# Linear attention pipeline: a new order of ScalarE's moves and of TensorE's products

## Time and profile before

| what | value |
|---|---|
| time, median of 3 runs | 2787.95 us (2787.81 to 2790.35) |
| the profiled execution's own time | 2791.28 us |
| its span in the trace | 2789.5 us |
| mean granted TensorE clock over the span | 0.89 |
| TensorE matmuls busy over the span | 2246.0 us (81%) |
| ScalarE busy over the span | 1388.1 us (50%) |

### The profile page before, as it was taken

The page is one execution under the profiler, slowest core; times in us unless marked ns, Lnnn a source line. Parts: engine busy times, 40 slices in busy tenths (PEclk is TensorE's granted clock), DMA queues, the critical chain, the costliest instruction groups (busy, mean ns, idle before and its releaser), DMA issues. The chain is left out here.

```text
span 2789.5 us, 42839 instructions
## 1 busy us (share of the span) xinstructions
PE 2246.0 (81%) x15196; PEld 1529.7 (55%) x15196; DVE 1768.2 (63%) x4423; ACT 1388.1 (50%) x3630; POOL 718.1 (26%) x472
## 2 busy tenths in 40 slices
PE   5888887987988797897555888777776988689977
PEld 4666664663654464564335776243423766466647
DVE  5555555875964794794655664338355999447863
ACT  3444444763864584683621224554554765316750
POOL 0000001641640461461022431000010878041000
PEclk8999999989999998999767989798987999778986
DMA  1000002000100210110102320000001221100010
GB/s 54 13 13 13 13 1 73 21 20 19 24 17 5 81 25 12 24 28 4 47 9 54 74 53 18 11 11 3 6 11 33 87 72 53 64 10 1 2 64 16
DMA packets 79044, 80.94 MB, mean 29 GB/s; under 512 B 28624, under 2 KB 63952, under 8 KB 77808
## 3 DMA queue, kind: packets, MB, share of 16 engines
q1 hardware_dynamic: 78832, 78.19, 9.8%
HBM read 53.94 MB, written 8.52 MB: 22 GB/s over the span
## 5 line engine op out<-in xcount | busy, mean ns | idle before, releaser
L1016 ACT ACTIVATE window_s<-window_s,window_soft 128x128 f32<-128x128 f32 x512 | 197.8, 394 | 5.0 <-DVE window_soft L1179 5.0
L1094 POOL TENSOR_TENSOR window_pa<-window_pa,window_pb 128x1024 f32<-128x1024 f32 x64 | 151.5, 2366 | 152.3 <-DVE window_pb L1161 152.3
L1086 POOL TENSOR_TENSOR window_s<-window_s,window_soft 128x512 f32<-128x512 f32 x128 | 133.0, 1040 | 218.6 <-DVE window_soft L1116 218.4
L1179 DVE CUSTOM_DVE_ANT_0 window_s<-ps,window_mask,window_nrn 128x128 f32<-128x128 f32 x512 | 148.7, 347 | 46.7 <-PE ps L861 29.9
L3129 DVE TENSOR_TENSOR_SCAN mamba_bx<-ps,mamba_ab 128x256 f32<-128x256 f32 x256 | 154.6, 670 | 18.9 <-PE ps L2915 18.9
L824 PE MATMUL ps<-window_wa,window_sh 128*128 128x512 f32 x256 | 132.4, 643 | 41.6 <-DVE window_pb L1161 28.9
L417 PE MATMUL ps<-linattn_h,linattn_wb 128*128 128x512 f32 x192 | 107.5, 647 | 55.2 <-ACT linattn_h L494 55.2
L3299 ACT ACTIVATE rope_p<-ps,rope_mx 128x128 f32<-128x128 f32 (+1 forms) x256 | 104.3, 419 | 53.1 <-DVE rope_mx L3353 53.1
L2912 PE MATMUL ps<-mamba_m,mamba_xt 128*128 128x129 f32 x512 | 102.8, 283 | 29.6 <-ACT mamba_m L2987 20.6
L582 POOL TENSOR_TENSOR linattn_y<-linattn_y,linattn_wa 128x512 f32<-128x512 f32 x24 | 28.3, 1179 | 374.6 <-DVE linattn_xn L621 374.6
L83 PE MATMUL ps<-x,consts 128*128 128x512 f32 x120 | 78.4, 814 | 46.1 <-PEq L53 40.5
(11 more groups left out here) (607 smaller groups left out, 6243.3 us busy)
## 6 DMA issues: line engine op xcount, KB each, us to landing
mamba_cbr<-mamba_c SPq DMA_DIRECT2D x32, 512.0 KB, 3.6
window_vs<-window_vt SPq DMA_DIRECT2D x64, 128.0 KB, 2.3
delta_xi<-delta_x SPq DMA_DIRECT2D x16, 512.0 KB, 5.1
switch_w<-in_switch_w SPq DMA_DIRECT2D x4, 2048.0 KB, 10.0
window_wa<-in_window_wa SPq DMA_DIRECT2D x4, 1152.0 KB, 6.8
linattn_wb<-in_linattn_wb SPq DMA_DIRECT2D x6, 513.0 KB, 3.6
window_wb<-in_window_wb SPq DMA_DIRECT2D x4, 537.5 KB, 7.7
window_sh<-y SPq DMA_DIRECT2D x16, 128.0 KB, 2.2
```

The source lines that it names most:

```text
L1016: a = nc.scalar.activation(s[:, k % 2, e, c, :], s[:, k % 2, e, c, :], ACT.Exp, scale=-1.0, bias=soft[:, k % 2, e, 1, c:c + 1], accum_out= ...
L1086: nc.gpsimd.tensor_tensor(s[:, k % 2, e], s[:, k % 2, e], soft[:, k % 2, e, 3, :].unsqueeze(2).to_broadcast([P, QC, P]), ALU.mult)\
L1094: nc.gpsimd.tensor_tensor(own, own, pb[:, :, :, :].rearrange("p a h d -> p (a h d)"), ALU.add)\
L1179: v = nc.vector.tensor_tensor_reduce(s[:, k % 2, e, c, :], K.ps[:, B_S + e, toks(c, P)], mask[:, k % 2, :], nrn[:, k % 4, h:h + 1], 3e38, ...
```

```diff
--- before.py
+++ after.py
@@ -443,23 +443,22 @@
                     turn_queries(s - 1)
                 if m:
                     turn(1, s - 2)
-                    hidden(s - 2, 0)
                 if a:
                     queries(s)
+                    keys(s)
+                if m:
+                    hidden(s - 2, 0)
+                if b:
+                    contexts(s - 1)
                 if m:
                     hidden(s - 2, 1)
                 if b:
-                    contexts(s - 1)
-                if a:
-                    keys(s)
+                    weigh(s - 1)
                 if m:
                     hidden(s - 2, 2)
-                if b:
-                    weigh(s - 1)
+                    hidden(s - 2, 3)
                 if a:
                     project_values(s)
-                if m:
-                    hidden(s - 2, 3)
                 if b:
                     project(s - 1)
                 if s == N + 1:
@@ -547,30 +546,29 @@
                 a, b, m = s < N, 1 <= s <= N, s >= 2
                 if a:
                     move_h(0, s)
-                if s + 1 < NJ:
-                    first_rstd(s + 1)
-                if s + 1 < N:
-                    rstd(0, s + 1)
                 if b:
                     move_keys(s - 1)
                     move_queries(s - 1)
                 if m:
                     move_h(1, s - 2)
-                    leaky(s - 2, 0)
+                if s + 1 < NJ:
+                    first_rstd(s + 1)
+                if s + 1 < N:
+                    rstd(0, s + 1)
                 if a:
                     query_exps(s)
                 if m:
+                    leaky(s - 2, 0)
                     leaky(s - 2, 1)
+                if b:
+                    scale_weights(s - 1)
                 if a:
                     key_exps(s)
                 if m:
                     leaky(s - 2, 2)
-                if b:
-                    scale_weights(s - 1)
+                    leaky(s - 2, 3)
                 if a:
                     move_values(s)
-                if m:
-                    leaky(s - 2, 3)
                 if b:
                     rstd(1, s - 1)
 
```

## The result

| | before | after |
|---|---|---|
| time, median | 2789.04 us (4 runs, 2787.81 to 2790.35) | 2715.74 us (4 runs, 2713.40 to 2718.09) |
| the profiled execution's own time | 2791.28 us | 2716.01 us |
| its span | 2789.5 us | 2714.2 us |
| last product of the stage starts at | 448.5 us | 375.3 us |
| steady step of the stage | 16.66 us; of steps 5 to 22 ten are longer (17.13 to 17.57) | 13.87 us, all 20 from step 4 on |

The ratio after to before is 0.9737, 95% interval 0.972 to 0.9754: 73 us less. The stage's last product starts 73.2 us earlier, and the two spans differ by 75.3 us. So the gain lies in the stage; the 2 us behind it are no more than the runs of one kernel differ among themselves (2787.81 to 2790.35, 2713.40 to 2718.09). A step's length is here the distance between the starts of the queries of two successive pairs, and step n the one that ends with the queries of pair n.

The account below looks back on a forecast made before the run. TensorE was taken to bound the linear attention stage, nearly all its idle time being one wait per step. 2788 - 51, with small terms either way, gave 2737 us, range 2728 to 2753.

Parts of the forecast that it names:

- The mechanism: Linear attention steps: queries and keys run before the first hidden product, and the MLP input's move, without rstd between, ends before them.
- 22 x 2.33 = 51 us: TensorE's idle time before the first hidden product goes from the 22 steps 2 to 23, 2.33 us each.
- The clock: Rival: a stage without gaps held at granted clock 0.81, some 67 us more, ending at 2804 us; slower given 0.03.
- The early steps: First steps of the stage: VectorE's statistics wait for an rstd behind the moves, which may cost 1 to 3 us.
- The last leaky activation: Late in a step, behind the key exponentials, it ends just before the output products; a miss costs up to 0.3 us a step.

## Why the time fell further than predicted

The main cause of the 73 us is that one wait per step is gone: TensorE stood before the first hidden product until ScalarE had moved the MLP's input. Its waits for that move, 24 of them, fell from 55.2 us in all to 1.8, and the steady step from 16.66 to 13.87 us. The prediction named this cause and was wrong in the size: it said 2737 us, 2728 to 2753, and 2715.74 was measured. A step's length is the distance between the starts of the queries of successive pairs, and step n is the one that ends with the queries of pair n. Point by point:

**The mechanism: right.** It was said that queries and keys, which need only the attention input, would cover the time, and that the MLP input's move would end earlier without the rstd (the reciprocal standard deviation, for which ScalarE waits for VectorE) in between. Both parts work and both are needed: with ScalarE's moves first alone the kernel took 2744.25 us and a step 15.30; with the rstd put back in front of the moves in the changed kernel, 2737.72 us and 14.78. In the changed kernel the move ends 1.55 us after the second transposes' start (before: 2.91); 1.75 was forecast.

**The term "22 x 2.33 = 51 us": undersized, by about 8 us in steps 5 to 22.** It was said that each of the 22 full steps would lose the 2.33 us that the timeline prints as TensorE's idle time ahead of the first hidden product. That column counts from the printed end of the transposes (0.63 us after their start). From start to start the distance fell from 2.96 to 0.46, so 2.50. The Trainium skill, Perfetto Trace Analysis, on the Tensor Engine Instruction, says that the end of a matmul in the trace is estimated and not observed; this trace agrees: in the changed kernel the group of transposes printed with 0.63 us has the next products start 0.46 us after its own start. Besides, three groups of products each took 0.1 us longer before. The first hidden product's share of the step was 0.96 us and is 0.86; the projection's was 1.00 and is 0.90; the output products' was 3.66 and is 3.57. In the last two the weight load had come too late to start under the product ahead. The timeline of the kernel before has:

```profile
217.18 0.97 PEld L406 LDWEIGHTS ps<-linattn_cw,linattn_qt 128*128 128x128 f32 x8 [0.68 <-ACT linattn_cw L532]
217.19 1.16 PE L406 MATMUL ps<-linattn_cw,linattn_qt 128*128 128x128 f32 x8
...
218.16 0.30 PEld L426 LDWEIGHTS ps<-linattn_wb,linattn_hid 128*128 128x128 f32 x2
218.18 0.36 PE L426 MATMUL ps<-linattn_wb,linattn_hid 128*128 128x128 f32 x1
```

and that of the changed kernel:

```profile
222.38 0.97 PEld L406 LDWEIGHTS ps<-linattn_cw,linattn_qt 128*128 128x128 f32 x8
222.49 1.06 PE L406 MATMUL ps<-linattn_cw,linattn_qt 128*128 128x128 f32 x8
...
223.28 0.30 PEld L426 LDWEIGHTS ps<-linattn_wb,linattn_hid 128*128 128x128 f32 x2
223.39 0.39 PE L426 MATMUL ps<-linattn_wb,linattn_hid 128*128 128x128 f32 x2
```

The load starts 0.11 us ahead of its product instead of 0.01 to 0.02. That the late load makes the 0.1 us is read from these rows; no run changed it alone. The Trainium skill, TensorE: Matmul & The Clock Gate, on what each phase is for, says that weight loads are pulled ahead of products in flight; the rows agree, for loads whose operand is ready in time. Together 2.50 + 0.29 = 2.79 us a step, the measured 16.66 - 13.87.

**The clock: missed, 7.4 us in the steady steps.** The prediction used TensorE's clock only as a danger, for a stage without gaps: 0.81 in an early stretch, 2804 us if it lasted. It went the other way, and the sum had no term for it. Before, ten of 18 steps took 17.13 to 17.57 instead of 16.66 us, because in five places, each on the border of two steps, the first products after the wait ran at half speed. The granted clock from 50 to 370 us was 0.96 and is 1.00 in the changed kernel, and from 52 to 68 us, the early stretch, 0.81 and 1.00. Three products put into the wait of the kernel before, with the wait itself kept, took all ten long steps away and made that kernel 6.5 us faster. Why only five of 18 equal waits were followed by slow products stays open. The Trainium skill, TensorE: Matmul & The Clock Gate, on what is actually happening, says that an idle TensorE falls to 1.2 GHz and a busy one gets 2.4; the trace agrees, with 1.87 against 0.96 us for the same product.

**The early steps: sign wrong.** It was said that VectorE's statistics, waiting for an rstd that stands behind the moves, may cost 1 to 3 us. Steps 2 to 4 shrank by 14.4 us together, against 7.0 in the sum. Of these, 10.6 came with the moves first alone. In these steps VectorE has the stage's first LayerNorm to do besides, and ScalarE's rstd stood waiting for it with the keys' move behind. The kernel before:

```profile
35.20 0.30 ACT L484 ACTIVATE linattn_rs<-linattn_mv,consts 128x4 f32<-128x4 f32 x1 [2.50 <-DVE linattn_mv L613]
...
35.64 0.58 ACT L520 ACTIVATE linattn_kt<-ps 128x512 f32<-128x512 f32 x1
...
36.27 1.16 PE L392 MATMUL ps<-linattn_kt,linattn_vt 128*128 128x128 f32 x8 [3.68 <-ACT linattn_kt L520]
```

In the changed kernel the keys' move starts at 31.04 and the contexts at 33.07. The rstd of the first LayerNorm starts at 31.99 where it was at 32.16; counted from the stage's first queries (23.19 and 23.40) that is 0.04 us later, so the cost that was feared is next to nothing. The longest of the 24 waits, 5.8 us, was the same stop one step later, and was priced like the others.

**The last leaky activation "just before the output products want it": too pessimistic.** It ends at 222.64, 0.75 us ahead of the output products at 223.39; before, it ended at 218.11, with them at 218.18. That margin rests on two parts of the change: ScalarE's new order behind the moves (the rear order), and TensorE's hidden products placed between attention's (the spreading). Without the spreading the step is 14.08 us, without the rear order 14.41, without both 14.33.

The sum: in steps 5 to 22, 18 x 2.50 = 45.0 for the wait, 18 x 0.29 = 5.2 for late starts (1.8 behind the wait, 3.4 behind late weights and activations), 7.4 clock; 14.4 in steps 2 to 4 (where clock and waits were not parted); 1.5 in step 23; 0.2 ahead of all, and 0.6 given back in the tail: 73.1, with 73.2 in the traces. Of the 22 us beyond the forecast 51, 7.4 are clock, 8.3 the undersized step, 7.4 the early steps, and the rest (step 23, start and tail) takes 1.2 back.

## What to carry to other kernels

Where an engine that works in order serves two chains, put first what the limiting engine wants next, and behind it what waits for a third engine; and give the limiting engine work in between that needs only what is already there. Read the price of a wait from start to start, not from the idle column, and look for the price of the gap in the clock: compare the same product right after the wait and elsewhere, and count how many periods are longer than the shortest. A longest wait far above the mean of its row is a place of its own and wants its own look.

## What the runs showed that was not expected

A gap of 2.33 us that returns every 16.66 us, right behind four groups of transposes, was followed by products at half speed in five places of 18 steps. With a gap of 0.97 us (a step of 15.30) or 0.65 us (14.78) there was none from step 5 on. Keeping TensorE busy with products that nobody reads made the kernel before 0.25% faster (ratio 0.9975, 0.9964 to 0.9985). And two rearrangements that bring 0.25 us and -0.08 us a step one at a time bring 0.46 us together: ScalarE's new order behind the moves, and the hidden products spread between attention's. Each alone leaves the last activation ending when or after the output products are due.
